# Four score products before four first-pass products: another order inside a step of an attention kernel

## The chip, the cores and the metric

The kernel runs on one core of a Trainium2 chip. The metric is the device time of one execution in microseconds; lower is better. Times below are in microseconds (us) unless marked ns.

## The reference

One transformer layer over x of shape 2 x 2048 x 256 in float32: attention with 16 heads of width 16 and clipped relative positions, a layer norm, then a mixture of 8 experts of which 2 are used for each batch entry (chosen from the mean over the sequence), and two more layer norms. What matters here is the attention:

```python
q, k, v = proj(Wq, bq), proj(Wk, bk), proj(Wv, bv)      # 2 x 16 heads x 2048 x 16
idx = jnp.clip(pos[None, :] - pos[:, None], -20, 20) + 20
attn1 = jnp.einsum('bhqd,bhkd->bhqk', q, k)
attn2 = jnp.einsum('bhqd,qkd->bhqk', q, rel_k[idx])
attn = jax.nn.softmax((attn1 + attn2) / scale, axis=-1)
w1 = jnp.einsum('bhqk,bhkd->bhqd', attn, v)
w2 = jnp.einsum('bhqk,qkd->bhqd', attn, rel_v[idx])
out = (w1 + w2) @ Wo.T + bo
```

## The kernel before, in words

The program has three stages: projections (to about 245 us of the span), attention (to about 2225), experts (to the end). The edit is in the attention stage.

Attention goes through 8 groups (2 batch entries x 4 groups of 4 heads), each in 4 chunks of 512 queries; there are 32 chunks. A chunk has 16 **steps**, one for each tile of 128 keys, in an order that `ORDER` gives; `STEPS` is 512. A step handles one key tile against the chunk's 512 queries for the four heads of the group.

The softmax needs the row maximum before the exponentials, so there are two passes. The **first pass** of a chunk computes all scores once with queries on the partitions, only for their maxima: 64 jobs of kind "m", each a product of 128 queries by 512 keys (line 697), a job on TensorE followed by a maximum over the bank on VectorE (line 948). It runs ahead: while the steps of a chunk run, each step also takes four first-pass jobs of the chunk after it. In the **second pass**, `scores(s, h)` computes the scores with keys on the partitions for head h (line 765), VectorE adds the relative-position band where the tile is near the diagonal (`add_band`, line 988), ScalarE takes the exponential (line 867), and `sums(s)` multiplies by the values and accumulates (line 784). `sums(s - 1)` is issued in step s, after the scores and the jobs of that step.

Of the four jobs in a step, one or two touch the diagonal. These are "banded": after their product they need correction products (line 705, `corrected_maxima`). `quad_of_jobs` issues the corrections only after all four products, and only then counts such a job as done (`close`); the jobs are sorted so that banded ones come last. The other jobs are counted at their product.

Some steps carry further jobs: "r" turns the finished maxima of the next chunk (line 713) and is issued once per chunk, four steps before its end, after VectorE has split them in three parts (`split_maxima`, lines 926 to 930); "d" computes a part of the relative-position corrections for queries to come (line 678) and is taken by VectorE or ScalarE (`BY_ACT`), eight of them twice per group; "w" and "t" finish the group before (lines 726, 730, 741). The first first-pass job after a batch of "d" waits until all of them are taken.

Banks set the order. Score products go round `BANKS = 4` PSUM banks: the product for head h waits for the exponential of head h in the step before. Jobs of all kinds go round `JOB_BANKS = 3` banks: `job_on_pe(j)` waits until job j - 3 was taken. Every engine has one queue, in the order of its block; each of the four compute engines goes through the same list of steps on its own, linked by counting semaphores. At the second step of a chunk, ScalarE copies the chunk's finished sums out (line 874) between the exponentials of heads 1 and 2, and `sums` of the new chunk waits for it (line 779).

In a step TensorE issues now: score 0, job 0, score 1, job 1, score 2, job 2, score 3, job 3, corrections, sums of the step before, further jobs. VectorE issues: band 0, take job 0, band 1, take job 1, band 2, band 3, take jobs 2 and 3, further takes. In 20 of the 512 steps, at the very end, there are no first-pass jobs; there the four scores and the four bands follow on each other without jobs between.

Of the kernel before, what the change touches and what calls it, by code (L numbers as in the profile page):

```python
# [16 lines left out]
HG = 4  # L17
# [7 lines left out]
QC = S // CH  # L25
# [482 lines left out]
def correction_moves(bt, bank, batch, k):  # L508

    r0 = KSTEP * k
    flat = bank.rearrange("p (r x) -> p x r", r=KSTEP)
    src = bank.rearrange("p (r c h i) -> p c h i r", c=QC // 2, h=HG, i=TPC)
    here = QC // 2 * batch
    own = bt[:, here:here + QC // 2, :, :, :].rearrange("p c h i x -> p (c h i) x")[:, :, EDGE + r0:EDGE + r0 + KSTEP]
    if r0 < EDGE:
        moves = [(own[0:3 * EDGE], flat[0:3 * EDGE])]
        n = min(KSTEP, MR - r0)
        for i in range(TPC):  # L520
            first = 0 if i or batch else 1
            c0, c1 = (here, here + QC // 2) if i else (here + first - 1, here + QC // 2 - 1)
            moves.append((bt[3 * EDGE:P, c0:c1, :, (i - 1) % TPC, 5 * EDGE + r0:5 * EDGE + r0 + n],
                          src[3 * EDGE:P, first:, :, i, 0:n]))
        return moves
    if r0 < 3 * EDGE:
        return [(own, flat)]
    return [(own[0:EDGE], flat[EDGE:2 * EDGE]), (own[EDGE:2 * EDGE], flat[EDGE:2 * EDGE]), (own[HALF:P], flat[HALF:P])]


def last_corner_moves(bt, bank, lower, batch, k):

    r0 = max(KSTEP * k, P - MR)
    n, x = KSTEP * (k + 1) - r0, r0 - (P - MR)
    src = bank.rearrange("p (r c h i) -> p c h i r", c=QC // 2, h=HG, i=TPC)
    here = QC // 2 * batch
    moves = []
    for i in range(TPC):  # L540
        end = i == TPC - 1
        last = QC // 2 - (1 if end and batch else 0)
        c0 = here + (1 if end else 0)
        to = EDGE - MR + x
        moves.append((bt[0:EDGE, c0:c0 + last, :, (i + 1) % TPC, to:to + n].rearrange("p c h x -> p (c h) x"),
                      src[0:EDGE, 0:last, :, i, KSTEP - n:KSTEP].rearrange("p c h r -> p (c h) r"),
                      lower[:, x:x + n].unsqueeze(1).to_broadcast([EDGE, HG * last, n])))
    return moves
# [13 lines left out]
def schedule():  # L562

    before = [("d", 0, 0, k) for k in range(UNITS)] + first_pass(0) + [("r", 0)] + first_pass(1)[:QC * LEAD]
    flow = [job for n in range(1, NCH) for job in first_pass(n)][QC * LEAD:]
    steps = [[] for _ in range(STEPS)]
    for t in range(STEPS):
        n, i = divmod(t, QT)  # L570
        g, c = divmod(n, QC)
        mine = steps[t]
        mine += flow[QC * t:QC * (t + 1)]
        if c == 0 and g and 1 <= i <= TURNS:
            mine.append(("w", g - 1, i - 1))
        if n + 1 < NCH and i == QT - LEAD - 1:
            mine.append(("r", n + 1))
        if c == 0 and g and i in (5, 7, 9, 11):
            mine.append(("t", g - 1, (i - 5) // 2))
        if c == 0 and QT - LEAD - UNITS <= i < QT - LEAD:  # L580
            mine.append(("d", g, 1, i - (QT - LEAD - UNITS)))
        if c == 2 and g + 1 < B * NG and QT - LEAD - UNITS <= i < QT - LEAD:
            mine.append(("d", g + 1, 0, i - (QT - LEAD - UNITS)))
    last = B * NG - 1
    after = [("w", last, k) for k in range(TURNS)] + [("t", last, k) for k in range(TURNS)]
    return before, steps, after


def attention(nc, t):
# [5 lines left out]
    with ExitStack() as ctx:  # L595
# [27 lines left out]
        before, steps, after = schedule()  # L623
# [43 lines left out]
        def _(pe):  # L667
# [79 lines left out]
            def job_on_pe(j):  # L747
                if j >= JOB_BANKS:
                    free = j - JOB_BANKS
                    if act_takes(JOBS[free]):  # L750
                        pe.wait_ge(s_atk, by_act[free])
                    else:
                        pe.wait_ge(s_dtk, by_dve[free])
                return run[JOBS[j][0]](JOBS[j], j)
# [34 lines left out]
            def banded(j):  # L789
                job = JOBS[j]  # L790
                return job[0] == "m" and len(near_keys(job[1], job[3], job[4])) > 0

            def close(j, mm):
                if banded(j):
                    mm = corrected_maxima(JOBS[j], j)
                mm.then_inc(s_job, 1)
# [12 lines left out]
            def quad_of_jobs(j, product):  # L809


                ends = []
                for h in range(HG):
                    product(h)
                    mm = job_on_pe(j + h)
                    if banded(j + h):
                        ends.append((j + h, mm))
                    else:
                        mm.then_inc(s_job, 1)
                for one, mm in ends:  # L820
                    close(one, mm)

            in_turn(0, len(before))
            j = len(before)
            for s in range(STEPS):
                mine = len(steps[s])
                quad = QC if mine and steps[s][0][0] == "m" else 0
# [93 lines left out]
        def _(dve):  # L921
# [10 lines left out]
            def take(j):  # L932
                job = JOBS[j]
                if act_takes(job):
                    return
                dve.wait_ge(s_job, j + 1)
                bank = sc[:, j % JOB_BANKS, :]
                if job[0] == "d":
                    _, g, batch, k = job
                    for dst, src in correction_moves(bt, bank, batch, k):  # L940
                        ins = dve.tensor_copy(dst, src)  # L941
                    if KSTEP * (k + 1) > P - MR:
                        for dst, src, mask in last_corner_moves(bt, bank, lower, batch, k):
                            ins = dve.tensor_tensor(dst, src, mask, ALU.mult)  # L944
                    ins.then_inc(s_dtk, 1)
                elif job[0] == "m":
                    _, n, h, i, kc = job
                    dve.tensor_reduce(mx[:, TPC * h + i, kc:kc + 1], bank, AX.X, ALU.max).then_inc(s_dtk, 1)  # L948
                    if job == first_pass(n)[-1]:
                        split_maxima(j)  # L950
                elif job[0] == "r":
                    if job[1]:
                        dve.wait_ge(s_row, 16 * PARTS * job[1])
                    dve.tensor_copy(mt[:, :, :], bank[0:HG * TPC, 0:HALF * PARTS].bitcast(BF16).rearrange(
                        "p (a x) -> p a x", a=PARTS)).then_inc(s_dtk, 1)
                    dve.wait_ge(s_dtk, by_dve[j])
                    dve.sem_inc(s_mt, 1)
                elif job[0] == "w":
                    _, g, k = job
                    if k == 0:  # L960
                        dve.wait_ge(s_oc, QC * (g + 1))
                    per = CH // (S // EDGE)
                    view = osb[:, :].rearrange("p (a c b) -> p b c a", c=TPC, b=EDGE)[:, per * k:per * (k + 1), :, :]
                    dve.tensor_tensor(view, bank.rearrange("p (b c a) -> p b c a", b=per, c=TPC), view, ALU.add
                                      ).then_inc(s_dtk, 1)
                else:
                    _, g, k = job
                    rows = bank.rearrange("p (q h d) -> p q h d", q=TPC, h=HG)
                    dve.reciprocal(rcp[:, :, :], rows[:, :, :, HD]).then_inc(s_rcp, 1)
                    dve.wait_ge(s_rcp, TURNS * g + k + 1)  # L970
                    if k == 0 and g:
                        dve.wait_ge(s_out, 16 * g)
                    dve.tensor_tensor(on[:, TPC * k:TPC * k + TPC, :, :], rows[:, :, :, 0:HD],
                                      rcp[:, :, :].unsqueeze(3).to_broadcast([P, TPC, HG, HD]), ALU.mult).then_inc(s_dtk, 1)
                    dve.wait_ge(s_dtk, by_dve[j])
                    dve.sem_inc(s_on, 1)
# [18 lines left out]
            j = 0  # L995
# [1 line left out]
                take(j)  # L997
                j += 1
            for s in range(STEPS):
                quad = QC if steps[s] and steps[s][0][0] == "m" else 0  # L1000
                for h in range(HG):
                    if bands[s]:
                        add_band(s, h)
                    if quad and h < 2:
                        take(j + h)
                for i in range(min(quad, 2), len(steps[s])):
                    take(j + i)
                j += len(steps[s])
            for job in after:
# [517 lines left out]
```

## Time and profile before

| what | us |
|---|---|
| median of 3 runs | 2859.11 |
| lowest and highest | 2854.94, 2861.26 |
| the profiled execution | 2857.13 |
| its span, first to last instruction | 2855.3 |
| mean granted TensorE clock | 0.939 |

The span is the time between the first and the last instruction of the profiled execution; 1.8 us of its device time lie outside. Engines are PE (TensorE matmul), PEld (TensorE weight load, which overlaps PE), DVE (VectorE), ACT (ScalarE), POOL (GpSimd), SP (SyncE, which issues the DMAs). A matmul of 512 columns is shown with its whole way through the array, about 0.38 us, while the next may start 0.22 later, so neighbouring matmul rows overlap and a busy TensorE in the page is not one at its peak. In a timeline, like instructions that follow on each other are merged into one row with a count (x4); the bracket at the end is the idle time of the engine before the row and who ended it.

### The profile page before, as it was taken

The numbers are of one execution on the slowest core, as the hardware profiler recorded it, in microseconds if no ns is written. First come the engines' busy times: TensorE is split into PE (matmuls) and PEld (weight loads), VectorE is DVE, ScalarE is ACT, GpSimd is POOL, SyncE is SP. The second block draws the span as 40 slices with busy tenths as digits, with TensorE's granted clock in tenths as the row PEclk, the third lists the DMA queues.
The fourth block names the chain that finished last, engine by engine and source line by source line (L and its number), as shares of the span: only waits on it lengthen the run. The fifth ranks groups of instructions, "written<-read, shape, count | busy, mean of one in ns | idle before, by whom it ended". The sixth has DMA issues, their size and how long they took to land. (4 is left out here: it accounts for less than half of the span.)

```text
span 2855.3 us, 56926 instructions
## 1 busy us (share of the span) xinstructions
PE 2579.4 (90%) x23558; PEld 1328.8 (47%) x23558; DVE 1874.6 (66%) x3909; ACT 1371.4 (48%) x2556; POOL 629.6 (22%) x1309
## 2 busy tenths in 40 slices
PE   7769999999998999999999999999999569999996
PEld 4334344444444454444435444443543346666665
DVE  5578878788787878778787877888784322222112
ACT  3313556465555646555564655565468113232221
POOL 4330321122132112213211221222123101102112
PEclk9857999999999999999999999999999879999998
DMA  4920100120020002002100200210000330002000
GB/s 124 198 76 5 34 20 2 24 42 2 6 41 21 2 14 51 1 2 42 23 2 13 52 2 2 39 27 2 9 2 1 73 104 15 8 8 74 1 15 15
DMA packets 116758, 85.07 MB, mean 30 GB/s; under 512 B 64462, under 2 KB 111922, under 8 KB 116498
## 3 DMA queue, kind: packets, MB, share of 16 engines
q1 hardware_dynamic: 116498, 81.43, 12.6%
q8 instruction: 185, 3.03, 0.4%
q14 instruction: 75, 0.61, 0.1%
HBM read 54.06 MB, written 26.90 MB: 28 GB/s over the span
## 5 line engine op out<-in xcount | busy, mean ns | idle before, releaser
L867 ACT ACTIVATE pr<-st_ps 128x512 f32<-128x512 f32 x2048 | 1097.7, 603 | 758.5 <-PE st_ps L765 407.6
L948 DVE TENSOR_REDUCE mx<-sc_ps 128x1 f32<-128x512 f32 x2048 | 1313.0, 684 | 181.8 <-PE sc_ps L697 138.0
L697 PE MATMUL sc_ps<-ks,qs 102*128 102x512 bf16 (+7 forms) x2432 | 808.1, 361 | 78.6 <-DVE bt L944 70.7
L917 POOL COPY pw<-pr 32x128 f32<-32x128 f32 (+2 forms) x1136 | 453.6, 399 | 1569.6 <-ACT pr L867 1510.3
L765 PE MATMUL st_ps<-qs,ks 102*128 102x512 bf16 (+7 forms) x2432 | 791.8, 355 | 0.3
L784 PE MATMUL o_ps<-pr,vs 128*17 128x512 f32 (+9 forms) x5120 | 597.1, 519 | 0.6 <-ACT pr L867 0.6
L765 PEld LDWEIGHTS st_ps<-qs,ks 102*128 102x128 bf16 (+1 forms) x2432 | 232.9, 99 | 468.0 <-ACT pr L867 222.3
L697 PEld LDWEIGHTS sc_ps<-ks,qs 102*128 102x128 bf16 (+1 forms) x2432 | 233.6, 99 | 356.4 <-DVE mx L948 113.9
L705 PE MATMUL sc_ps<-ident,bt 128*32 128x32 f32 (+3 forms) x6016 | 257.2, 250 | 0.0
L1301 PE MATMUL hp_ps<-x1t,w1s 128*128 128x512 f32 x512 | 234.1, 612 | 20.7 <-ACT hid L1360 13.7
L705 PEld LDWEIGHTS sc_ps<-ident,bt 128*32 128x32 f32 x6016 | 185.0, 112 | 137.4 <-issue 136.7
L988 DVE TENSOR_TENSOR st_ps<-st_ps,bt 128x148 f32<-128x148 f32 (+2 forms) x704 | 183.5, 283 | 79.7 <-PE st_ps L765 72.4
L1312 PE MATMUL op_ps<-w2s,hid 128*128 128x256 f32 x1024 | 223.6, 379 | 0.0
L1451 DVE SCALAR_TENSOR_TENSOR y<-op_ps,wb,y 128x256 f32<-128x256 f32 x64 | 26.6, 478 | 293.0 <-PE op_ps L1312 293.0
L1360 ACT ACTIVATE hid<-hp_ps,b1s 128x512 f32<-128x512 f32 x128 | 86.2, 686 | 271.1 <-PE hp_ps L1301 270.9
L1312 PEld LDWEIGHTS op_ps<-w2s,hid 128*128 128x128 f32 x1024 | 194.5, 190 | 32.7 <-issue 7.0
L784 PEld LDWEIGHTS o_ps<-pr,vs 128*17 128x17 f32 (+1 forms) x5120 | 184.3, 100 | 27.8 <-issue 13.3
L1301 PEld LDWEIGHTS hp_ps<-x1t,w1s 128*128 128x128 f32 x512 | 98.7, 196 | 142.4 <-issue 112.4
L678 PEld LDWEIGHTS sc_ps<-qs,line 96*128 96x128 bf16 x2048 | 119.8, 115 | 75.1 <-DVE mx L948 38.8
L678 PE MATMUL sc_ps<-qs,line 96*128 96x32 bf16 x2048 | 138.1, 234 | 17.9 <-PEq L120 14.9
L941 DVE COPY bt<-sc_ps 32x512 f32<-32x512 f32 (+2 forms) x128 | 88.0, 688 | 45.8 <-PE sc_ps L678 44.7
L1209 POOL TENSOR_TENSOR z<-z,rows 128x256 f32<-128x256 f32 x32 | 27.0, 874 | 372.5 <-DVE z L1385 372.5
(156 smaller groups left out, 1267.0 us busy)
## 6 DMA issues: line engine op xcount, KB each, us to landing
qs<-q_parts SPq DMA_DIRECT2D x48, 256.0 KB, 4.1
ks<-k_parts SPq DMA_DIRECT2D x48, 256.0 KB
q_parts<-parts SPq DMA_DIRECT2D x32, 192.0 KB, 3.2
k_parts<-parts SPq DMA_DIRECT2D x32, 192.0 KB, 3.1
v_ones<-vst SPq DMA_DIRECT2D x8, 576.0 KB, 4.1
vs<-v_ones SPq DMA_DIRECT2D x8, 576.0 KB, 4.2
xn<-in_L_attn_hidden_states SPq DMA_DIRECT2D x8, 512.0 KB, 5.3
attended<-on SPq DMA_DIRECT2D x8, 512.0 KB, 5.1
```

The source lines that it names most:

```text
L678: mm = pe.matmul(sc[:, j % JOB_BANKS, w * i:w * (i + 1)], t["line"][:, P - 1 - r:2 * P - 1 - r], tiles[:, :, r], start=(i == 0), stop=True ...
L697: mm = pe.matmul(sc[:, j % JOB_BANKS, a - lo:e - lo], qs[0:rows, buf, c, h, P * i:P * i + P], ks[0:rows, buf, h, a:e], start=fresh, stop=T ...
L705: mm = pe.matmul(sc[EDGE * quad:EDGE * quad + EDGE, j % JOB_BANKS, a - CH * kc:a - CH * kc + n_k], bt[:, kt // TPC, h, kt % TPC, col:col + ...
L765: mm = pe.matmul(st[:, u % BANKS, a - CH * c:e - CH * c], ks[0:rows, buf, h, P * kt:P * kt + P], qs[0:rows, buf, c, h, a - CH * c:e - CH * ...
L784: mm = pe.matmul(ops[HP * h:HP * h + m, a - CH * c:e - CH * c], vs[:, buf, kt, VW * h:VW * h + m], pr[:, s % RING, h, a - CH * c:e - CH * ...
L867: act.activation(pr[:, s % RING, h, :], st[:, u % BANKS, :], ACT.Exp).then_inc(s_exp, 1)
L917: pool.tensor_copy(pw[dst:dst + k, :, :, q // EDGE % TPC, q // P], pr[src:src + k, s % RING, :, q - CH * c:q - CH * c + EDGE]).then_inc(s_ ...
L941: ins = dve.tensor_copy(dst, src)
L948: dve.tensor_reduce(mx[:, TPC * h + i, kc:kc + 1], bank, AX.X, ALU.max).then_inc(s_dtk, 1)
L988: dve.tensor_tensor(scores, scores, bt[:, kt // TPC, h, kt % TPC, col:col + e - a], ALU.add).then_inc(s_add, 1)
L1301: mm = pe.matmul(hp[:, f % 2, :], w1s[:, k, kk, P * f:P * f + P], x1t[:, b, kk, CH * c:CH * (c + 1)], start=(kk == 0), stop=(kk == KE - 1))
L1312: mm = pe.matmul(op[:, k, i // 2, E * (i % 2):E * (i % 2) + E], hid[:, m % 2, f, P * i:P * i + P], w2s[:, k, f, :], start=(f == 0), stop=( ...
```

## The change

In a step TensorE issues the four score products first, then the four first-pass products. VectorE adds the four bands first, then takes the jobs in order. Nothing else differs; the first-pass jobs ahead of the first step (where `product` does nothing) keep their order.

```diff
@@ -812,6 +812,7 @@
                 ends = []
                 for h in range(HG):
                     product(h)
+                for h in range(HG):
                     mm = job_on_pe(j + h)
                     if banded(j + h):
                         ends.append((j + h, mm))
@@ -997,13 +998,10 @@
             for s in range(STEPS):
-                quad = QC if steps[s] and steps[s][0][0] == "m" else 0
                 for h in range(HG):
                     if bands[s]:
                         add_band(s, h)
-                    if quad and h < 2:
-                        take(j + h)
-                for i in range(min(quad, 2), len(steps[s])):
+                for i in range(len(steps[s])):
                     take(j + i)
                 j += len(steps[s])
```

## Rows read from the trace of the kernel before

**Rows 1.** The page, part 1: busy time, share, instructions of each engine.

```profile
PE 2579.4 (90%) x23558; PEld 1328.8 (47%) x23558; DVE 1874.6 (66%) x3909; ACT 1371.4 (48%) x2556; POOL 629.6 (22%) x1309
```

**Rows 2.** Groups of VectorE instructions by form: count, busy, mean ns, idle before.

```profile
L948 DVE TENSOR_REDUCE mx<-sc_ps 128x1 f32<-128x512 f32 x2048 | 1313.0, 684 | 181.8 <-PE sc_ps L697 138.0 <-PE sc_ps L705 39.3
L988 DVE TENSOR_TENSOR st_ps<-st_ps,bt 128x168 f32<-128x168 f32 x256 | 79.1, 333 | 31.2 <-PE st_ps L765 29.0
```

**Rows 3.** Timeline (start, duration, instruction) of a plain step, TensorE and VectorE.

```profile
819.87 0.39 PE L765 MATMUL st_ps<-qs,ks 105*128 105x512 bf16 x1
820.10 0.38 PE L697 MATMUL sc_ps<-ks,qs 105*128 105x512 bf16 x1
...
820.51 1.29 DVE L948 TENSOR_REDUCE mx<-sc_ps 128x1 f32<-128x512 f32 x2 [0.33 <-PE sc_ps L697]
...
821.39 0.38 PE L697 MATMUL sc_ps<-ks,qs 102*128 102x512 bf16 x1
...
821.99 1.29 DVE L948 TENSOR_REDUCE mx<-sc_ps 128x1 f32<-128x512 f32 x2 [0.19 <-PE sc_ps L705]
...
822.99 0.39 PE L765 MATMUL st_ps<-qs,ks 105*128 105x512 bf16 x1
```

**Rows 4.** Timeline, TensorE: three steps with a "d" job, first and last products.

```profile
885.62 0.39 PE L765 MATMUL st_ps<-qs,ks 105*128 105x512 bf16 x1
...
887.14 0.38 PE L697 MATMUL sc_ps<-ks,qs 102*128 102x512 bf16 x1
...
889.64 0.40 PE L765 MATMUL st_ps<-qs,ks 102*128 102x256 bf16 x2
...
891.68 0.38 PE L697 MATMUL sc_ps<-ks,qs 105*128 105x128 bf16 x2
...
894.17 0.40 PE L765 MATMUL st_ps<-qs,ks 105*128 105x512 bf16 x1
...
895.92 0.38 PE L697 MATMUL sc_ps<-ks,qs 105*128 105x256 bf16 x2
...
898.42 0.40 PE L765 MATMUL st_ps<-qs,ks 102*128 102x384 bf16 x2
...
900.23 0.39 PE L697 MATMUL sc_ps<-ks,qs 105*128 105x384 bf16 x2
```

**Rows 5.** Timeline of the step after a "w" job.

```profile
1001.00 0.39 PE L765 MATMUL st_ps<-qs,ks 102*128 102x512 bf16 x1
...
1002.14 2.48 DVE L948 TENSOR_REDUCE mx<-sc_ps 128x1 f32<-128x512 f32 x4
...
1002.88 0.11 PEld L697 LDWEIGHTS sc_ps<-ks,qs 105*128 105x128 bf16 x2 [0.48 <-DVE mx L948]
```

**Rows 6.** Timeline of one of the last 16 steps, without first-pass jobs.

```profile
2191.07 1.06 PE L765 MATMUL st_ps<-qs,ks 102*128 102x256 bf16 x8
2191.50 1.06 DVE L988 TENSOR_TENSOR st_ps<-st_ps,bt 128x168 f32<-128x168 f32 x4 [3.23 <-PE st_ps L765]
```

**Rows 7.** Timeline, TensorE: the step with the copy-out, which began at 822.99.

```profile
825.59 0.39 PE L779 MATMUL o_ps<-ks,zeros 96*128 96x512 bf16 x1 [0.28 <-ACT osb L874]
...
826.90 0.39 PE L765 MATMUL st_ps<-qs,ks 105*128 105x512 bf16 x1
```

**Rows 8.** Timeline, VectorE: the split of the maxima in a step with "r".

```profile
978.83 0.22 DVE L926 TENSOR_REDUCE mneg<-mx 128x16 f32<-128x64 f32 x1
```

**Rows 9.** Timeline of a step after "d" and "r", TensorE and VectorE.

```profile
926.28 0.59 PE L697 MATMUL sc_ps<-ks,qs 102*128 102x512 bf16 x1 [2.94 <-DVE bt L944]
...
926.90 0.69 DVE L948 TENSOR_REDUCE mx<-sc_ps 128x1 f32<-128x512 f32 x1 [0.77 <-PE sc_ps L697]
...
928.79 0.63 PE L697 MATMUL sc_ps<-ks,qs 102*128 102x512 bf16 x1
```

**Rows 10.** Stretches: length, busy time (x instructions) of each engine, granted clock, DMA.

```profile
220.00:245.00 25.00, 22.86 (x138) 7.72 (x137) 21.92 (x40) 0.00 (x0) 0.00 (x0) 0.50 0.01 1
975.37:980.29 4.92, 3.44 (x34) 1.37 (x33) 3.50 (x9) 2.06 (x4) 0.00 (x0) 1.00 0.00 0
```

## The prediction

> **What bounds the kernel now.** I read the page first: TensorE is busy for 90% of the span, VectorE 66%, ScalarE 48% [rows 1]. That doesn't say which of them sets a step, so the next view is the groups of instructions. In it the two VectorE jobs that this edit reorders stand out: the row maximum over a bank (line 948) takes 684 ns, and the sum with a band (line 988) 333 ns in its widest form [rows 2]. Then I read the timeline of single steps, TensorE and VectorE beside each other.
>
> A plain step goes so [rows 3]: first score product at 819.87, first first-pass product 0.22 later, and so on alternating; the fourth first-pass product, called job 3 here, starts at 821.39, 1.52 us after the step, and the next step starts at 822.99, 3.12 after it. The eight products lie 0.217 apart (1.52 over 7) with no hole; then come the corrections and the sums. VectorE starts its first maximum 0.64 into the step, 0.41 after the start of its product. So TensorE sets the plain step. VectorE has slack: four maxima started in a row take 2.48 to 2.65, so one each 0.61 or a little more [rows 5].
>
> Two things in the code make the order delicate. There are three banks for jobs, so job 3 can't start before VectorE has read job 0's; and TensorE's queue is in order, so behind a waiting job 3 stand the corrections, the sums of the step before, and all of the next step. The trace has both facts. In a step that starts at 1001.00 the first maximum is held back to 1002.14; it lasts 0.68, and the weights of job 3 load at 1002.88, 0.06 after its end, not at +1.52 [rows 5]. And the delay isn't made up: with job 3 at +1.52 (885.62 to 887.14) a step with a correction job lasts 4.02; with job 3 at +2.04 (889.64 to 891.68) it lasts 4.53; with job 3 at +1.75 it lasts 4.25 [rows 4]. 0.52 later, 0.51 longer; 0.23 later, 0.23 longer.
>
> **The change, part by part.** Nothing is added or removed: the same instructions, waits and DMAs, in another order on two engines. The SP and POOL queues are not touched; their waits are on counts that come a little later with each step, and the loads were issued many steps ahead.
>
> *Plain step without a band.* Four scores go first: job 0 starts at 4 x 0.217 = +0.88 (with the 0.22 or 0.23 of the first). Its maximum starts 0.41 later at +1.29, ends at +1.97, and job 3 starts 0.06 later at +2.03. Its place in line would have been +1.52 as before, since eight products are still eight. So TensorE stands still for 0.51, exposed, as the three steps above show. Does more pile up? The third maximum starts 0.60 after job 3 (821.39 to 821.99 [rows 3]), as job 2 is closed by its corrections only then; so at +2.63, the fourth at +3.24, and it ends near +3.92, which is 0.3 into the next step of 3.63; the next step's job 2 needs that bank at +1.31. No second wait. The exponentials come earlier than before: score 3 at +0.65 needs the last exponential of the step before, which with four in 2.07 to 2.10 is done before +3. No wait there either.
>
> *Step with a band.* All four bands go first. The last 16 steps show how that looks, since they already have four scores in a row: first score at 2191.07, bands from 2191.50 (+0.43), four in 1.06 [rows 6], so one each 0.24, and a maximum behind them starts near +0.43 + 4 x 0.24 = +1.40 instead of +1.29. Only the widest form (256 instructions, 64 steps) [rows 2] costs this 0.10; the others are through before +1.32.
>
> How many of which: 512 steps, 492 of them with four jobs (31 chunks x 64 jobs, less 16 done ahead, over 4). 28 have a value-table job (w), 120 a correction job (d), 31 the turned maxima (r); 7 have w and d, 15 d and r. That leaves 335 without any. Of these 24 contain the copy-out wait and 15 follow on a d-and-r step, so 296 are plain.
>
> - 296 plain: x 0.51 = +151; 32 of them with the widest band, x 0.10 = +3.
> - 98 steps with d but neither w nor r: where ScalarE's corrections already hold job 3 to +2.04 (15 steps [rows 4]) nothing is added; where they hold it to +1.75 (15 steps) 0.28 each, +4. Where VectorE takes the correction job before the bands (30 steps): 16 have no bands and are like a plain step, x 0.51 = +8; 14 with bands have job 3 now at +1.81 (898.42 to 900.23 [rows 4]), the bands start at about +0.83 (its maximum starts 1.81 - 0.06 - 0.68 = +1.07 now, behind one band of 0.24), the maximum of job 0 comes at +1.80 and job 3 at +2.54: x 0.73 = +10. The other 38: x 0.51 = +19. Together +41, with 1 for bands +42.
> - 21 steps after a w: job 3 is at +1.88 already [rows 5]; x 0.15 = +3.
> - 31 steps with the copy-out: now the sums wait for ScalarE, and a step of this kind lasts 3.91 [rows 7]. Afterwards this wait is hidden under that for job 3: 3.12 + 0.22 for the zeroing product + 0.51 = 3.85. Here -0.06, but up to +0.4 where the wait was shorter; I take +4 for all.
> - 16 steps with r and without d: TensorE waits at the end of the step for the split maxima. VectorE's fourth maximum ends 3.42 after the start of the step now (the split begins at 978.83 [rows 8], the step at 975.37 [rows 10], 0.04 between), and near +3.92 afterwards, since job 3 and with it the corrections of jobs 2 and 3 come 0.51 later: x 0.50 = +8. The 15 with r and d are VectorE from end to end, in any order: 0.
> - 15 steps after those: their job 0 waits for VectorE's corrections, and three scores stand behind it. With the products then 0.42 apart, twice as far as above, job 3 starts 2.51 after job 0 (926.28 to 928.79 [rows 9]). With the scores out of the way it starts after one maximum: 0.62 + 0.69 + 0.06 = 1.37. A gain of 1.14: -17.
>
> Sum: 151 + 3 + 42 + 3 + 4 + 8 - 17 = +194 us. The profiled execution took 2857.1, so 3051; the median of the runs shown stands 2.0 above it, so I predict 3053.
>
> **The clock** is the unknown. Granted clock by stretch [rows 10]: in the r step (975.37 to 980.29) TensorE idles for 1.48 of 4.92 us (busy 3.44) and keeps 1.00, the 2.4 GHz level. In the stage before the steps, where it does only jobs in fours and waits for VectorE in each, it shows 0.50, the 1.2 GHz level, all through. A new step has 0.5 idle in 3.63, a smaller share than the r step. So I take the upper level. At the lower one a product takes (928.79 - 926.28) / 6 = 0.42 [rows 9] instead of 0.217: 1.6 us more for eight, with corrections and sums an estimated 2 us more a step. The Trainium skill, in "TensorE: Matmul & The Clock Gate", section "A second HAM failure mode: psum-queue depth-cycling", says that a kernel which cycles through banks and pauses briefly between groups of matmuls makes the clock swing between its levels. The new order does just this; the r step speaks against it. By that rule the time would be that of rival 2.
>
> **Rivals.**
> 1. *The wait at job 3 is longer than computed*, as VectorE falls behind: in a wide-band step bands and maxima take 4 x 0.24 + 4 x 0.61 = 3.4 of 3.7. If it starts each next step late, 0.7 per step in place of 0.51 on some 430 steps gives +82: 3135. For it: little slack; against: mostly every second step has bands. Chance 0.10.
> 2. *The clock swings.* If a quarter of the 460 or so delayed steps ran at the lower level at 2 us more, +230: about 3280. Chance 0.06.
> 3. *Not slower: the wait at job 3 is covered.* TensorE would have something to do in it, or the maximum would start sooner; then only the gains stay: 17 after the corrections, and about 18 at the 31 copy-outs (each at most 3.91 - 3.12 = 0.79), where the exponentials come sooner. That is -35: 2822 for the execution, 2824 for the median. It decides once the exposed wait is under 35 / 430 = 0.08 per step. For it: scores earlier means exponentials earlier, and the corrections' wait (2.94 at 926.28 [rows 9]) would have three more products in it. Against: the 0.51 for 0.52 of [rows 4]. Chance 0.03. That the order makes no difference at all (2859) is possible only in between: 0.01.
>
> **How the numbers follow.** My case has 0.80. Its own range: at the low end the lower-clock stretches after corrections go too, since TensorE works longer into that wait (up to 2 us at each of 15, -30), and copy-out and r terms are nil: 3005. At the high end every job-3 wait is 0.6: 3100. The range for 8 in 10 takes in part of rival 1: 3000 to 3115. This kernel's measurement tells 0.2% (6 us) from no change; slower by more than that 0.96, within it 0.01, faster 0.03.
>
> **What would show each step.** In the profile after: plain steps 3.6 apart in place of 3.12; in each, TensorE's weight load at the first-pass line idle about half a microsecond and more, released by the maximum; the first maximum 1.29 (1.40 behind wide bands) after the first score; TensorE's idle time some 200 us larger with unchanged counts; the copy-out wait gone; after d-and-r steps four first-pass products close together. Wrong I would be if job 3 still started at +1.5, if steps alternated between 3.1 and 3.6, or if the granted clock fell in plain steps.

## The result, and the profile after

| | us |
|---|---|
| before, median of 4 | 2857.03 (2852.43 to 2861.26) |
| after, median of 4 | 3073.78 (3071.43 to 3078.26) |
| ratio after / before | 1.0761, 95% interval 1.0742 to 1.0781 |
| profiled execution, span before / after | 2855.3 / 3069.7 |

The spans are those of the profiled executions. The change makes the kernel 7.6% slower, by 217 us on the medians and by 214.4 on the spans. The prediction was 3053, range 3000 to 3115.

The page's first part, and its groups for the lines of the steps (count | busy, mean ns | idle before, releasers). The edit shifts lines by one or two: 949 is the old 948, 989 the old 988.

```profile
PE 2647.8 (86%) x23558; PEld 1306.8 (43%) x23558; DVE 1892.5 (62%) x3909; ACT 1333.8 (43%) x2556; POOL 631.0 (21%) x1309
...
L949 DVE TENSOR_REDUCE mx<-sc_ps 128x1 f32<-128x512 f32 x2048 | 1288.5, 683 | 377.0 <-PE sc_ps L697 352.6
...
L697 PE MATMUL sc_ps<-ks,qs 102*128 102x512 bf16 (+7 forms) x2432 | 653.6, 362 | 231.6 <-DVE mx L949 174.4
```

The counts are those of [rows 1]; the maximum takes what it took, 683 ns [rows 2]. New is that TensorE stands idle for 174.4 us before first-pass products, released by VectorE's maximum; and VectorE's idle time before its maxima, released by first-pass products, grew from 138.0 [rows 2] to 352.6 us. Two engines wait for each other in turns: that is what an alternation with too few banks looks like.

A plain step after, TensorE and then VectorE (start, duration, instruction):

```profile
902.26 1.04 PE L765 MATMUL st_ps<-qs,ks 102*128 102x512 bf16 x4
903.14 0.81 PE L697 MATMUL sc_ps<-ks,qs 105*128 105x512 bf16 x3
904.30 0.39 PE L697 MATMUL sc_ps<-ks,qs 105*128 105x256 bf16 x2 [0.35 <-DVE mx L949]
904.63 0.43 PE L705 MATMUL sc_ps<-ident,bt 128*32 128x64 f32 x10
904.82 0.39 PE L784 MATMUL o_ps<-pr,vs 128*18 128x192 f32 x3
```

```profile
903.55 2.48 DVE L949 TENSOR_REDUCE mx<-sc_ps 128x1 f32<-128x512 f32 x4 [1.16 <-PE sc_ps L697]
```

Against [rows 3]: job 0 starts +0.88 after the step's first score (was +0.23), its maximum at +1.29 (was +0.64), job 3 at +2.04 (was +1.52); the next step starts at 905.91, +3.65 (was +3.12). The bracket shows 0.35 and not 0.51 of idle time, because a product is drawn with its way through the array: the starts are what to read.

The next step has the widest band:

```profile
906.34 1.06 DVE L989 TENSOR_TENSOR st_ps<-st_ps,bt 128x168 f32<-128x168 f32 x4 [0.30 <-PE st_ps L765]
907.31 2.64 DVE L949 TENSOR_REDUCE mx<-sc_ps 128x1 f32<-128x512 f32 x4
```

The bands stand as in [rows 6]; the maximum starts at +1.40, and the step lasts 3.72.

The step after "d" and "r", which answers to [rows 9], and two stretches (length, busy of each engine, granted clock):

```profile
996.65 1.04 PE L765 MATMUL st_ps<-qs,ks 105*128 105x512 bf16 x4
999.98 1.98 PE L697 MATMUL sc_ps<-ks,qs 102*128 102x512 bf16 x4 [2.29 <-DVE bt L945]
...
1002.46 1.89 PE L784 MATMUL o_ps<-pr,vs 128*18 128x512 f32 x5
1004.29 1.42 PE L765 MATMUL st_ps<-qs,ks 102*128 102x512 bf16 x4
```

```profile
902.26:905.91 3.65, 3.30 (x39) 1.47 (x38) 2.49 (x5) 2.06 (x4) 2.86 (x8) 1.00 0.02 4
999.60:1004.30 4.70, 4.32 (x23) 1.12 (x23) 2.81 (x6) 0.00 (x0) 0.00 (x0) 0.50 0.00 0
```

And the step with the copy-out, which answers to [rows 7] and began at 944.17:

```profile
946.95 0.39 PE L779 MATMUL o_ps<-ks,zeros 96*128 96x512 bf16 x1
947.27 1.05 PE L784 MATMUL o_ps<-pr,vs 128*17 128x512 f32 x8
948.26 0.39 PE L765 MATMUL st_ps<-qs,ks 105*128 105x512 bf16 x1
```

Taking the start of the first score product of all 512 steps in both traces gives the bill by kind of step, in the terms of the prediction:

| kind | steps | before | after | measured sum | predicted |
|---|---|---|---|---|---|
| plain, no or narrower band | 249 | 3.12 | 3.64 | +129.5 | 281 together: +146 |
| plain, widest band | 32 | 3.13 | 3.73 | +19.2 | |
| with d, without w and r | 98 | 4.02 to 5.58 | 4.55 to 5.56 | +44 | +42 |
| after a w | 21 | 5.0, 5.9 | 5.2, 6.1 | +3.7 | +3 |
| copy-out | 30 | 3.57, 3.91, 5.12 | 4.09, 4.09, 5.64 | +10.2 | +4 |
| r alone | 16 | 4.92 | 5.43 | +8.1 | +8 |
| d and r | 15 | 8.43 | 8.43 | 0 | 0 |
| after d and r | 15 | 8.39 | 7.55 | -12.5 | -17 |
| second after d and r | 15 | 3.32 | 4.00 | +10.3 | +8 (as plain) |
| all others and the other stages | | | | +2 | 0 |

### The profile page after: what moved, and what is told of

Its sections match the earlier page's. It is cut to its first block and busy times, and to the rows that moved or that the text cites. A ratio compares the mean times of both kernels' runs of the same rounds, so it can differ in the third digit from the quotient of the medians.

```text
span 3069.7 us, 56926 instructions
## 1 busy us (share of the span) xinstructions
PE 2647.8 (86%) x23558; PEld 1306.8 (43%) x23558; DVE 1892.5 (62%) x3909; ACT 1333.8 (43%) x2556; POOL 631.0 (21%) x1309
## 5 line engine op out<-in xcount | busy, mean ns | idle before, releaser
L949 DVE TENSOR_REDUCE mx<-sc_ps 128x1 f32<-128x512 f32 x2048 | 1288.5, 683 | 377.0 <-PE sc_ps L697 352.6
L868 ACT ACTIVATE pr<-st_ps 128x512 f32<-128x512 f32 x2048 | 1060.1, 604 | 975.9 <-PE st_ps L765 614.5
L697 PE MATMUL sc_ps<-ks,qs 102*128 102x512 bf16 (+7 forms) x2432 | 653.6, 362 | 231.6 <-DVE mx L949 174.4
L765 PE MATMUL st_ps<-qs,ks 102*128 102x512 bf16 (+7 forms) x2432 | 545.5, 353 | 0.3
L697 PEld LDWEIGHTS sc_ps<-ks,qs 102*128 102x128 bf16 (+1 forms) x2432 | 204.3, 98 | 678.6 <-DVE mx L949 433.8
L765 PEld LDWEIGHTS st_ps<-qs,ks 102*128 102x128 bf16 (+1 forms) x2432 | 196.5, 100 | 406.3 <-issue 199.0
L989 DVE TENSOR_TENSOR st_ps<-st_ps,bt 128x148 f32<-128x148 f32 (+2 forms) x704 | 164.3, 285 | 72.9 <-PE st_ps L765 62.0
```

Source lines behind the costliest of these rows:

```text
L697: mm = pe.matmul(sc[:, j % JOB_BANKS, a - lo:e - lo], qs[0:rows, buf, c, h, P * i:P * i + P], ks[0:rows, buf, h, a:e], start=fresh, stop=T ...
L765: mm = pe.matmul(st[:, u % BANKS, a - CH * c:e - CH * c], ks[0:rows, buf, h, P * kt:P * kt + P], qs[0:rows, buf, c, h, a - CH * c:e - CH * ...
L868: act.activation(pr[:, s % RING, h, :], st[:, u % BANKS, :], ACT.Exp).then_inc(s_exp, 1)
L989: dve.tensor_tensor(scores, scores, bt[:, kt // TPC, h, kt % TPC, col:col + e - a], ALU.add).then_inc(s_add, 1)
```

## Experiments

The theory: job 3 can't start before the maximum of job 0 has ended (three banks, an in-order queue), and scores ahead of job 0 push that maximum out; the loss is the empty time before job 3. First, each engine's half of the edit by itself.

**TensorE's order alone** (e1):

```diff
                 for h in range(HG):
                     product(h)
+                for h in range(HG):
                     mm = job_on_pe(j + h)
```

> Only TensorE's order is changed (four scores, then four jobs); VectorE keeps the old one (band 0, take 0, band 1, take 1, band 2, band 3, takes 2 and 3). Theory (job 3 waits for the first maximum, which comes later because job 0 comes later): nearly the whole loss is here. Plain steps 3.64 as after; wide-band steps 3.64 instead of 3.73, and the steps in which VectorE takes a correction job before wide bands lose some 0.5 less. About 3060 us. Rival (the loss is from VectorE's bands being put before its maxima): about 2860.

Measured 3069.68 us, ratio 1.0739 (1.0721 to 1.0756). Plain steps 3.65, those with the widest band 3.66 in place of 3.73; steps in which VectorE takes a correction job before wide bands 4.5 in place of 5.0, as expected. Against the expected 3060 the copy-out steps with a band took 0.46 more than after the whole change: with the old VectorE order the second exponential starts at +2.11 and not at +1.14, and so the copy-out behind it comes later. The whole change differs from this one by 4 us in the median and by nothing in the span of the profiled execution (3069.7 both), so the half on VectorE is not what costs in it.

**VectorE's order alone** (e2):

```diff
             for s in range(STEPS):
-                quad = QC if steps[s] and steps[s][0][0] == "m" else 0
                 for h in range(HG):
                     if bands[s]:
                         add_band(s, h)
-                    if quad and h < 2:
-                        take(j + h)
-                for i in range(min(quad, 2), len(steps[s])):
+                for i in range(len(steps[s])):
```

> Only VectorE's order is changed (four bands, then the takes); TensorE alternates as before. Theory: steps without a band stay at 3.12. In a step with bands the first maximum now stands behind the band of score 3, whose result is there at +1.30 + 0.43 = +1.73; so it starts near +1.97 (wide) and job 3 near +2.7 in place of +1.52: such steps last about 4.2 to 4.3. Some 150 of them x 1.15 = +170: about 3030 us. Rival (VectorE's order is free while TensorE sets the pace): 2860.

Measured 3052.34 us, ratio 1.0679 (1.0661 to 1.0697). A wide-band step, TensorE then VectorE:

```profile
891.09 0.40 PE L765 MATMUL st_ps<-qs,ks 102*128 102x256 bf16 x2
...
893.83 0.40 PE L697 MATMUL sc_ps<-ks,qs 105*128 105x128 bf16 x2 [1.03 <-DVE mx L948]
```

```profile
891.53 1.66 DVE L988 TENSOR_TENSOR st_ps<-st_ps,bt 128x168 f32<-128x168 f32 x4
893.09 2.48 DVE L948 TENSOR_REDUCE mx<-sc_ps 128x1 f32<-128x512 f32 x4
```

The first maximum starts at +2.00, job 3 at +2.74; the step lasts 4.33, and plain steps without a band stay at 3.12. The time is 22 us over the expected 3030; the steps with d and r and those right behind them, which the expectation left out, took 21 us more than before, and the granted clock stood at its lower level for some 75 us of the steps with d and r, in place of 27. So either half alone costs some 200 us, mainly by the same mechanism in different steps; together they cost 217, since bands whose scores are already there delay the maximum by little.

**How many scores ahead** (e3 and e4; VectorE's order as before). A threshold or a price for each?

```diff
-                for h in range(HG):
+                for h in range(3):                 # 2 in e4
                     product(h)
+                for h in range(HG):
+                    if h and h + 3 <= HG:          # h + 2 in e4
+                        product(h + 3 - 1)
                     mm = job_on_pe(j + h)
```

> Old VectorE order; TensorE: score 0, 1, 2, job 0, score 3, jobs 1, 2, 3. Theory with a threshold: job 0 starts at +0.66, its maximum at +1.07, job 3 at +1.81, 0.29 late: plain steps 3.41, about 0.29 x 400 = +116: 2970 us. Rival (each score moved ahead costs alike, a third of the loss each): 3001 us, plain steps 3.47.

> Old VectorE order; TensorE: score 0, 1, job 0, score 2, job 1, score 3, jobs 2, 3. Theory with a threshold: job 0 at +0.44, its maximum at +0.85, job 3 at +1.59, only 0.07 late: plain steps 3.19, about +28: 2885 us. Rival (each score moved ahead costs alike): 2929 us, plain steps 3.29.

Measured: three ahead 2966.92 us, ratio 1.0398 (1.0371 to 1.0426), plain steps 3.43; two ahead 2886.48 us, ratio 1.0096 (1.0075 to 1.0117), plain steps 3.21. The weight load of job 3 in a plain step, first with three ahead (step from 859.76), then with two (from 838.39):

```profile
861.58 0.10 PEld L697 LDWEIGHTS sc_ps<-ks,qs 102*128 102x128 bf16 x1 [0.63 <-DVE mx L951]
```

```profile
839.99 0.10 PEld L697 LDWEIGHTS sc_ps<-ks,qs 102*128 102x128 bf16 x1 [0.41 <-DVE mx L951]
```

+1.82 and +1.60 where +1.81 and +1.59 were computed, and the time is at 2967 and 2886 where the rule of a threshold said 2970 and 2885 and an equal price 3001 and 2929. In plain steps the price is the lateness of job 3 beyond +1.52: 0.30 and 0.08 later, 0.31 and 0.09 longer.

**How long VectorE holds the bank** (e5 in the new order, e6 in the old). Half of each maximum is left out.

```diff
-                    dve.tensor_reduce(mx[:, TPC * h + i, kc:kc + 1], bank, AX.X, ALU.max).then_inc(s_dtk, 1)
+                    dve.tensor_reduce(mx[:, TPC * h + i, kc:kc + 1], bank[:, 0:CH // 2], AX.X, ALU.max).then_inc(s_dtk, 1)
```

> The new order, but VectorE's maxima read only the first 256 of the 512 keys of a bank (half of each maximum is left out). Theory: the first maximum lasts an estimated 0.4 in place of 0.68, job 3 starts near +1.75, 0.23 late instead of 0.51, plain steps near 3.36. Against the same shortening in the old order the loss should be about 0.23 x 400 = 90 us instead of 217. Rival (the loss doesn't hang on how long VectorE reads the bank): plain steps stay at 3.64.

> The control: the old order with the same shortened maxima. Plain steps stay at 3.12, since TensorE sets them; the steps in which VectorE works from end to end (with r, with d and r) become shorter, together by 20 to 30 us: about 2830 us.

Measured 2909.67 us in the new order, ratio 1.0180 (1.0160 to 1.0201); 2810.85 in the old, ratio 0.9837 (0.9819 to 0.9855), somewhat more gained than expected, with plain steps at 3.12. The step of the new order that begins at 834.59:

```profile
835.88 0.76 DVE L949 TENSOR_REDUCE mx<-sc_ps 128x1 f32<-128x256 f32 x2 [1.51 <-PE sc_ps L697]
836.36 0.10 PEld L697 LDWEIGHTS sc_ps<-ks,qs 102*128 102x128 bf16 x1 [0.58 <-DVE mx L949]
```

Job 3's weights load at +1.77 and plain steps last 3.37, 0.25 over the control. The order costs 99 us here instead of 217. So the length of one maximum enters directly.

**Work in the gap** (e7). The sums go between job 2 and job 3.

```diff
                 for h in range(HG):
+                    if h == HG - 1:
+                        for one, mm in ends:
+                            close(one, mm)
+                        ends = []
+                        fill()                      # sums(s - 1)
                     mm = job_on_pe(j + h)
```

> The new order, but the sums of the step before are issued between job 2 and job 3 (with job 2's corrections before them), so TensorE has 1.0 us of work in the wait. Theory: job 3 comes at about +2.6, after the maximum of job 0 has ended (+1.97), TensorE has no hole, and plain steps without a band are back at 3.12; the late corrections of job 3 push VectorE's last maximum into the next step, so wide-band steps and r steps may keep 0.2 to 0.6: 2860 to 2920 us. Rival (the loss is not the empty time before job 3): about 3070 us.

Measured 2995.43 us, ratio 1.0480 (1.0460 to 1.0500): between the 2860 to 2920 of the theory and the 3070 of its rival, so something was missing. A plain step, TensorE:

```profile
873.31 1.04 PE L765 MATMUL st_ps<-qs,ks 105*128 105x512 bf16 x4
874.19 0.81 PE L697 MATMUL sc_ps<-ks,qs 105*128 105x512 bf16 x3
874.93 0.22 PE L705 MATMUL sc_ps<-ident,bt 128*32 128x32 f32 x1
...
875.98 0.39 PE L697 MATMUL sc_ps<-ks,qs 102*128 102x512 bf16 x1
876.29 0.49 PE L705 MATMUL sc_ps<-ident,bt 128*32 128x64 f32 x10
876.71 0.39 PE L765 MATMUL st_ps<-qs,ks 102*128 102x256 bf16 x2
```

Job 3 now starts at +2.67, right behind the sums, and TensorE no longer waits for a maximum before it. But this step lasts 3.40 and not 3.12. The corrections, which go to a quarter of the array each, overlap with the sums when these follow on them: 12 corrections and the sums take 1.28 together in the step shown of after (904.63 to 905.91). Here two corrections and the sums take 1.05 (874.93 to 875.98), and the other ten, now in front of a full-array product, take 0.42 by themselves (876.29 to 876.71): 0.19 more. And the step from a full-array product to quarter-array ones takes 0.31 instead of 0.217, now twice: another 0.09. Together 0.28, what the step grew. This agrees with the Trainium skill, "TensorEngine Tiling (Array Packing)", section "Key Properties": a change of the tiling mode drains the engine. No run here tells it from the change of type, bf16 to float32, that comes with it.

The empty time is gone, as the theory says; what stays of the loss is something else. Plain steps average 3.35, so 0.23 of their 0.52 stays, except for the 15 that follow an r step: these last 5.0, at a mean granted clock of 0.66, 28 us in all over the kernel before. The steps with r (5.66), with d and r (9.39) and with the copy-out (4.75, from 4.45) also grew against the change; that VectorE's last maxima come later is the likely reason, not a tested one.

**Four banks for jobs, three for scores** (e8).

```diff
-BANKS = 4
-JOB_BANKS = 3
+BANKS = 3
+JOB_BANKS = 4
```

> The new order with four banks for jobs and three for scores (there are eight in all). Theory: the wait at the first-pass line for the first maximum is gone, and a wait at the score line comes in its place: score 3 needs the exponential of score 0 of the same step, at +0.43 + 0.6 + 0.05 = +1.07 instead of +0.65 without bands (step 3.54), near +1.45 with them (3.9). About 3080 to 3110 us. Rival (the banks are not what job 3 waits for): the wait at the first-pass line stays, 3074 or more.

Measured 3163.48 us (two executions, 3153.54 and 3173.43), ratio 1.1072 (1.1025 to 1.1120). A step without a band, begun at 915.38, and the wait of the scores' weight loads for exponentials (in total, times, longest; 94.8 us in the change):

```profile
916.46 0.10 PEld L765 LDWEIGHTS st_ps<-qs,ks 105*128 105x128 bf16 x1 [0.75 <-ACT pr L868]
...
916.69 1.03 PE L697 MATMUL sc_ps<-ks,qs 105*128 105x512 bf16 x4
```

```profile
PEld st_ps L765 <- ACT pr L868: 516.6, 529, 4.0
```

Two steps with the same d job in different chunks (length, busy of each engine, granted clock):

```profile
1576.09:1582.95 6.86, 5.76 (x57) 3.11 (x54) 2.58 (x4) 3.09 (x9) 0.70 (x2) 0.75 0.01 4
1869.64:1874.95 5.31, 4.21 (x58) 2.39 (x56) 2.48 (x4) 3.09 (x9) 0.72 (x2) 1.00 0.01 3
```

The four jobs follow on each other without a wait, and the wait stands at score 3, at +1.08 as computed; the step lasts 3.56, with wide bands 4.0. The total is 53 to 83 us over what was expected, and two things were left out of the expectation. With three score banks ScalarE's corrections hold up the exponentials, and these the scores: the step at 1869.64 takes 5.31 at the upper clock level, and the same one of the change 4.56. And behind such waits the granted clock fell, which it did in no step of this kind in the change: the step at 1576.09 takes 6.86 at 0.75. The 21 steps with d in which it fell hold 47 us of the loss against the change, the 70 others of their kind 11, and ten plain steps at the lower level 14. TensorE's idle time at first-pass products, released by a maximum, is 5.2 us in place of 174.4. So the banks are what job 3 waits for; there is no bank to spare on the other side.

**Where scores first is right** (e9, e10, e11). The bill has one kind of step that got shorter. These start from the kernel before. `late[s]` is true for the 15 steps after the last correction job.

```diff
+                if late:
+                    for h in range(HG):
+                        product(h)
+                    between()                       # e10, e11: sums(s - 1)
                 for h in range(HG):
-                    product(h)
+                    if not late:
+                        product(h)
                     mm = job_on_pe(j + h)
...
-        if n + 1 < NCH and i == QT - LEAD - 1:      # e11 alone
+        if n + 1 < NCH and i == QT - LEAD:
             mine.append(("r", n + 1))
```

VectorE puts the four bands first in the same 15 steps.

> The old order everywhere but in the 15 steps that follow on a step with the last correction job; only these have four scores first (and bands first on VectorE). There TensorE waits some 3 us for VectorE's corrections at job 0, and the scores fit into this wait. Theory: these steps fall from 8.39 to about 7.55 as with the whole change, nothing else moves: -12, about 2845 us. Rival (scores first always costs): these steps grow by 0.5 and the time by 8.

> As before it, and in the same 15 steps the sums of the step before also go ahead of the jobs, into the wait. They took 1.0 us at the upper clock level and up to 2 at the lower. Theory: another 15 to 30 us: about 2825 us. Rival (VectorE's takes after the jobs set the end of these steps): no gain over 2845.

> As before it, and the job that turns the maxima (r) is issued one step later, so TensorE doesn't wait at the end of its step for VectorE's takes and the split of the maxima. It waits 1.5 to 1.8 us there in 31 steps: -50, about 2775 us. If VectorE is what sets those steps anyway (those with d and r), only the 16 others gain: about 2800 us.

Measured: e9 2844.25 us, ratio 0.9951 (0.9933 to 0.9968); e10 2830.19, ratio 0.9908 (0.9887 to 0.9928); e11 2786.04, ratio 0.9752 (0.9731 to 0.9773). The late steps fall from 8.39 to 7.45 in e9 and to 5.55 in e10. One of e10, which begins at 909.69:

```profile
909.69 1.04 PE L766 MATMUL st_ps<-qs,ks 105*128 105x512 bf16 x4
910.67 1.05 PE L785 MATMUL o_ps<-pr,vs 128*18 128x512 f32 x8
913.03 0.81 PE L698 MATMUL sc_ps<-ks,qs 102*128 102x512 bf16 x3 [1.31 <-DVE bt L950]
```

Scores and sums lie in the wait for VectorE's corrections; less of it is empty. The 1.9 us that e10 gains a step over e9 is more than the 1.0 that the sums take at the upper clock level: over these 15 steps the mean granted clock is 0.92, where it is 0.57 in e9. How the gain splits between order and clock no run shows. The step after it takes 4.13 instead of 3.32, at 0.76, so part goes back. In e11 the steps that held r alone fall from 4.92 to 3.11, the plain length, and those that held d and r from 8.43 to 7.00; the plain steps that hold the job now take 3.70, 9 us in all. So most of the wait at r, for the split maxima of [rows 8], was avoidable by issuing its job a step later. e11 is the fastest version of the study.

## Why the prediction held, and where its terms were off

- *TensorE sets the plain step, and a late job 3 isn't made up.* Shown: two ahead, three ahead and four ahead give plain steps of 3.21, 3.43 and 3.64, against job 3 at +1.60, +1.82 and +2.04.
- *Job 0 at +0.88, maximum at +1.29, job 3 at +2.03.* The trace has +0.88, +1.29, +2.04; the term of the plain steps was 146 for 281 of them and came to 149.
- *The widest bands add 0.10.* They added 0.09.
- *d steps +42, after w +3, r +8, d and r 0:* measured +44, +3.7, +8.1, 0. The last 0 is in part luck: the eight of these steps without a t job grew by 1.3 us together, and the seven with one became 1.3 shorter.
- *Copy-out +4:* mis-sized; it was +10.2. The wait is hidden as said (no bracket in the row at line 779), but the steps last 4.09 and not 3.85. The term priced the zeroing product at its 0.22. It is a full-array product between quarter-array ones, and parts the corrections from the sums as in e7: corrections, zeroing and sums take 0.42, 0.32 and 0.99 (946.53 to 948.26), 1.73 in place of 1.28. The copy-out steps without a band, which lasted 3.57 before, had this 0.45 already and no wait. So the wait of the banded ones was 0.34 (3.91 - 3.57), not 0.79 as rival 3 allowed.
- *The steps after d and r, -17:* mis-sized; -12.5 there. Job 0 to job 3 was the 1.37 computed (1.38 on average over the 15 steps, 2.49 before; the row of four lasts 1.98 with the last product's 0.6). But from job 3 to the end of the step it took 2.86 on average instead of 2.58, since the sums ran at the lower clock level more often to the end: 1002.46 with 1.89 for five (1.34 for the same five in the step of [rows 9]), and the next step's four scores took 1.42 instead of 1.04. The stretch from 999.60 shows 0.50. What the step gained in order, it lost in part because the clock came up at a later point of the work; the step behind it grew by 0.68 and not by 0.51.
- *The clock holds in plain steps.* It did: 1.00 in the stretch shown, with the wait at job 3 in it, and in all 281 plain steps. The rule of the Trainium skill on cycling through banks ("TensorE: Matmul & The Clock Gate", "A second HAM failure mode: psum-queue depth-cycling") named the same pattern, and here the trace does not agree with it: idle moments of half a microsecond in 3.65 didn't bring the clock down, and mean granted clock is 0.944 after, 0.939 before. Rival 2, 3280, did not come. With the longer waits of e7 and e8 the clock did fall, in 15 and ten plain steps and in e8's steps with d.
- *Rival 1* (VectorE falls behind) did not come either: its idle time before maxima grew from 181.8 [rows 2] to 377.0 us. *Rival 3* (not slower) asked for work that covers the wait at job 3; there was none in the new order, and where e7 put some there, the wait was gone.

The sum of the terms was 194 and came to 214 on the spans: 6 from the copy-out, 7 from the steps behind corrections, 3 from the plain steps, 2 from the d steps and 2 from outside.

## What to carry to other kernels

With N banks in rotation and an in-order queue, product k + N waits for the reader of product k; the work interleaved between them (here scores, against 0.41 + 0.68 + 0.06 from the start of a product to its bank's release) is the cover of this wait, and moving it ahead of the group lays the wait bare. Where the first product of a group waits for something long instead, all that doesn't depend on it belongs in front. Keep small tiled products next to other tiled ones, and full-array products together.

## What the runs showed of the hardware

- Quarter-array products next to quarter-array sums overlap: in a step with 12 corrections the sums start 0.19 after the first one (904.63 to 904.82), while ten ahead of a full-array product hold it off for 0.42 (876.29 to 876.71). The step from a full-array product to quarter-array ones takes 0.31 and not 0.217. A 0.22 product put between corrections and sums costs 0.45.
- Two maxima in a row over 128 x 256 took VectorE 0.76, two over 128 x 512 1.29 [rows 3].
- The granted clock stayed at 1.00 in all 281 plain steps, with an idle moment of half a microsecond before job 3 in each, and stood at 0.50 through the stretch shown after the long wait for corrections (999.60 to 1004.30). Behind the waits of e8 the same work took 6.86 at 0.75 and 5.31 at 1.00.
